# A macaron layer (MoE, linear attention, MoE): the order of the work between the shared units and the expert-tile loop

**Profile.** One profiled execution on the slowest core, in us unless ns is written; L12 is line 12 of the kernel. 1 busy time (PEld: TensorE's weight loads), 2 busy tenths in 40 slices (PEclk: granted clock), 3 DMA queues, 4 the chain that ended last, 5 costly groups with the idle time before them and its releaser, 6 DMA issues.

```text
span 461.8 us, 9139 instructions
## 1 busy us (share of the span) xinstructions
PE 426.9 (92%) x2288; PEld 330.4 (72%) x2293; DVE 278.0 (60%) x875; ACT 213.9 (46%) x581; POOL 193.0 (42%) x212
## 2 busy tenths in 40 slices
PE   7998956999999999997987998999999999999997
PEld 3755634898888998553567975655679999999855
DVE  6759666566655666396396655534246666666554
ACT  3374660466555666151746542111036665666510
POOL 3278720244444444490054414777004444444530
PEclk9599979899999999997998997999999999999999
DMA  8999960465768442840000009994214444444174
GB/s 262 378 409 231 333 202 29 177 211 192 258 233 301 145 129 92 309 165 0 0 1 0 2 15 405 404 327 145 81 51 128 142 136 133 131 139 131 72 295 172
DMA packets 37376, 80.41 MB, mean 174 GB/s; under 512 B 5680, under 2 KB 27056, under 8 KB 35824
## 3 DMA queue, kind: packets, MB, share of 16 engines
q1 hardware_dynamic: 29744, 58.07, 37.5%
q0 software_dynamic: 7584, 21.77, 12.6%
HBM read 44.28 MB, written 35.54 MB: 173 GB/s over the span
## 4 chain that ended last, share of the span: by engine, by line
PE 79%; DVE 9%; issue 4%; POOL 3%; ACT 2%; DMA 2%; DVEq 0%; SPq 0%
PE ps L464 8%; PE ps L488 8%; PE ps L521 7%; PE ps L517 7%; PE ps L518 6%; PE ps L469 6%; PE ps L500 5%; PE ps L529 4%; PE ps L644 4%; PE ps L547 3%; POOL WR L1032 3%; PE ps L549 2%; PE ps L548 2%; PE ps L553 2%; PE ps L551 2%
## 5 line engine op out<-in xcount | busy, mean ns | idle before, releaser
L989 POOL DMA_INDIRECT results<-ar,idx x94 | 90.1, 959 | 151.8 <-ACT ar L814 148.6
L981 POOL DMA_INDIRECT slots<-XR,pos x64 | 64.9, 1013 | 45.6 <-DVE pos L1167 26.7
L1207 DVE SCALAR_TENSOR_TENSOR ar<-ps,XR,ar 128x176 f32<-128x176 f32 x94 | 37.7, 401 | 65.7 <-ACT ar L803 65.7
L517 PE MATMUL ps<-WH,xt 128*128 x188 | 62.9, 335 | 1.6 <-ACT xt L798 1.5
L518 PE MATMUL ps<-WL,xt 128*128 x188 | 61.1, 325 | 0.0
L803 ACT ACTIVATE ar<-ps 128x176 f32<-128x176 f32 x94 | 29.9, 318 | 67.2 <-PE ps L521 67.2
L488 PE MATMUL ps<-WS,ar 128*128 128x256 f32 (+1 forms) x192 | 48.1, 397 | 7.7 <-issue 5.3
L488 PEld LDWEIGHTS ps<-WS,ar 128*128 128x128 f32 (+1 forms) x192 | 37.4, 198 | 22.8 <-issue 14.3
L521 PE MATMUL ps<-WH,xl 128*128 x188 | 46.6, 329 | 3.0 <-DVE xl L1224 2.9
L464 PE MATMUL ps<-XT,WS 128*128 128x512 f32 x96 | 48.4, 629 | 0.0
L1224 DVE TENSOR_TENSOR xl<-ps,xt 128x256 fp32r<-128x256 f32 x94 | 39.9, 424 | 12.5 <-ACT xt L798 5.5
(11 more groups left out here) (163 smaller groups left out, 842.0 us busy)
## 6 DMA issues: line engine op xcount, KB each, us to landing
XR<-slots SPq DMA_DIRECT2D x94, 144.0 KB, 2.5
WR<-results SPq DMA_DIRECT2D x16, 512.0 KB, 6.8
WR<-w SPq DMA_DIRECT2D x4, 1408.0 KB, 16.0
wl<-WL SPq DMA_DIRECT2D x4, 1408.0 KB, 5.8
WL<-wl SPq DMA_DIRECT2D x4, 1408.0 KB, 12.0
slots<-zeros SPq DMA_DIRECT2D x33, 144.0 KB, 5.9
W2R<-w2a SPq DMA_DIRECT2D x1, 2048.0 KB, 23.0
w2l<-W2L SPq DMA_DIRECT2D x1, 2048.0 KB, 7.2
```

Of the source, the lines that this page charges most:

```text
L517: pe.matmul(to, token, WH[:, bass.ds(e, 1), k, :].rearrange("p a n -> p (a n)"), start=k == 0, stop=False)
L981: pool.indirect_dma_start(out=slots_dram[:, :], out_offset=bass.IndirectOffsetOnAxis(ap=pos[:, t, r:r + 1], axis=0), in_=XR[:, t, :], in_o ...
L989: pool.indirect_dma_start(out=results_dram[:, :], out_offset=bass.IndirectOffsetOnAxis(ap=idx[:, i:i + 1], axis=0), in_=ys[i % NY], in_off ...
```

**Timings so far.**

| what | value |
|---|---|
| median of 3 runs | 462.16 us (462.12 to 462.64) |
| the profiled execution | 463.61 us, span 461.8 us |
| TensorE busy | 426.9 us (92%), granted clock 0.956 in the mean |
| VectorE, ScalarE, GpSimd busy | 278.0 (60%), 213.9 (46%), 193.0 us (42%) |
| HBM | 44.28 MB read, 35.54 MB written |

**Reference program.**

```python
def ffn(x, gate_w, sgate_w, w13, w2, shared_gate_up_w, shared_down_w):   # 16 experts, 4 of them for each token
    shared = _silu_and_mul(x @ shared_gate_up_w.T) @ shared_down_w.T     # 704 hidden channels
    shared = shared * sigmoid(x @ sgate_w.T)
    routing_weights = softmax(x @ gate_w.T)
    topk_w, topk_ids = top_k(routing_weights, 4)
    def body(acc, ew):
        w13_e, w2_e, e = ew
        coef = sum(where(topk_ids == e, topk_w, 0.0), axis=-1)
        h = _silu_and_mul(x @ w13_e.T)                                   # 176 hidden channels
        return acc + (h @ w2_e.T) * coef[:, None], None
    return shared + scan(body, zeros, (w13, w2, arange(16)))

x = x + 0.5 * ffn(layernorm(x), ...)
x = x + attention(layernorm(x), ...)
x = x + 0.5 * ffn(layernorm(x), ...)                                     # the same weights
```

**Patch.** W2's second block (`w2b`) is loaded ahead of its first (`w2a`). It is parted in two portions, behind units 4 and 5, instead of as a whole behind unit 6; the first block is rounded behind unit 6 instead of unit 5. The ranks of the second half of the tokens come ahead of the second unit on TensorE. On VectorE, `tables` and the first half's sums move two units and one unit back in the first pass, and the second half's sums go from ahead of the loop into its first turn, in both passes. Of the fillers ahead of the loop, the group of 6 becomes one of 8 in the first pass, the group of 18 goes in the second, and the eight behind the first turn of slots become three. In the last adding up, TensorE takes two tiles instead of four, and GpSimd and VectorE the other two.

```diff
@@ constants
 W2_STEP, W2B_STEP = 4, 2
-ROUNDED2, PARTED2 = 5, 6
+ROUNDED2 = 6
+PARTED2 = {4: range(0, 4), 5: range(4, NE // W2B_STEP)}
...
+        SUMMED = NT - 2
+
         def by_tensor(f, t):
-            return f == 1 and t >= NT // 2
+            return f == 1 and t >= SUMMED
...
-            return 2 * NT + 3 * min(t + 1, NT // 2) + max(t + 1 - NT // 2, 0)
+            return 2 * NT + 3 * min(t + 1, SUMMED) + max(t + 1 - SUMMED, 0)
@@ def _(sp):
-            sp.dma_start(W2R[:, :, :], w2a).then_inc(s_w2, 16)
 
             sp.wait_ge(s_w2z, 1)
             for at in (0, RB):
                 sp.dma_start(W2Q[at:at + FB, :, :], w2b).then_inc(s_w2q, 16)
+            sp.dma_start(W2R[:, :, :], w2a).then_inc(s_w2, 16)
@@ def _(pe): ffn
                     unit_in(0, 0)
-                    unit_in(0, 1)
 
                     pe.wait_ge(s_pos, 1)
                     ranks(0, 1)
+                    unit_in(0, 1)
                     unit_out(0, 0)
                     unit_in(0, 2)
...
                 unit_out(f, FRONT[f] - 1)
 
-                keep_warm((6, 18)[f], 6)
+                if f == 0:
+                    keep_warm(8, 6)
                 pe.wait_ge(s_tab, f + 1)
                 e = [None] * TL
                 e[0] = expert(0)
                 slot_turn(f, 0)
-                keep_warm(8, 6)
+                keep_warm(3, 6)
@@ def _(act):
             def part2(u):
+                for n in PARTED2.get(u, ()):
+
+                    if n == 0:
+                        act.wait_ge(s_w2q, 32)
+                        act.wait_ge(s_last, 1)
+                    some = slice(n * W2B_STEP, (n + 1) * W2B_STEP)
+                    wait(act, s_w2d, n - 1)
+                    act.activation(ps[RB:P, 2 + n % 2, :].rearrange("p (e n) -> p e n", n=D), W2Q[RB:P, some, :], ACT.Copy).then_inc(s_w2t, 1)
+                    act.wait_ge(s_w2t, n + 1)
+                    act.activation(W2B[:, some, :], W2Q[:, some, :], ACT.Copy).then_inc(s_w2b, 1)
                 if u == ROUNDED2:
...
-                if u == PARTED2:
...
@@ def _(dve):
             def part2(u):
 
-                if u == PARTED2:
-                    for n in range(NE // W2B_STEP):
...
+                for n in PARTED2.get(u, ()):
...
@@ slots
                     if i < TL:
                         twice(i)
+                    if i == 0:
+                        shared_sums(f, 1, FRONT[f])
                     if 1 <= i <= TL:
                         turned(i - 1)
@@ combine
                 if by_tensor(f, t):
-                    dve.wait_ge(s_cmb, t - NT // 2 + 1)
+                    dve.wait_ge(s_cmb, t - SUMMED + 1)
@@ ffn
                 for u in range(1, FRONT[f]):
                     unit(f, u)
-                    if u == 4:
-                        tables(f)
                     if f == 0:
                         part(u)
                         part2(u)
-                    if u == NJ:
+                    if u == (6, 4)[f]:
+                        tables(f)
+                    if u == (7, NJ)[f]:
                         shared_sums(f, 0, NJ)
-                shared_sums(f, 1, FRONT[f])
                 if f == 0:
                     part2a()
                 slots(f)
```

More of the change, by code:

```diff
@@ L832, in part2 @@
                         act.activation(W2H[:, e:e + W2_STEP, :], W2R[:, e:e + W2_STEP, :], ACT.Copy).then_inc(s_w2h, 1)
-                if u == PARTED2:
-                    act.wait_ge(s_w2q, 32)
-                    act.wait_ge(s_last, 1)
-                    for n in range(NE // W2B_STEP):
[L838 to L842, removed]
             def part(u):
@@ L1090, in part2 @@
             def part2(u):
-                if u == PARTED2:
[L1093 to L1098, removed]
+                for n in PARTED2.get(u, ()):
+                    some = slice(n * W2B_STEP, (n + 1) * W2B_STEP)
+                    dve.wait_ge(s_w2b, n + 1)
+                    dve.wait_ge(s_w2t, n + 1)
+                    dve.tensor_tensor(W2B[RB:P, some, :], ps[RB:P, 2 + n % 2, :].rearrange("p (e n) -> p e n", n=D),
+                                      W2B[RB:P, some, :].bitcast(F32), ALU.subtract).then_inc(s_w2d, 1)
             def part2a():
```

**Outcome.** The edit saved 2.7% of the run time.

| | kernel before | kernel changed |
|---|---|---|
| median of 10 runs (lowest to highest) | 462.54 us (456.96 to 467.89) | 449.57 us (446.26 to 452.12) |
| ratio | 1 | 0.9729, 95% interval 0.9689 to 0.9769 |
| a second comparison | 461.98 us (7 runs) | 445.79 us (4 runs, 442.03 to 451.25), ratio 0.9671 (0.9591 to 0.9751) |
| profiled execution, span | 463.61 us, 461.8 us | 447.25 us, 445.4 us |

The kernel is faster by 2.7% (13.0 us) in the first comparison and by 3.3% (16.2 us by the medians) in the second. A ratio is taken over the runs in the fast state alone and a median over all, so a ratio is not the quotient of two medians. They differ in the first pass, so the first is called profile A (445.4 us), and that of the second comparison profile B (440.2 us).

A forecast was written before the change was run, and what follows sets the result against it. The prediction took the hand-over from the shared units to the expert-tile loop, once per feed-forward pass, as the bound. Gains of 7.5 (first pass), 3.5 (second) and 1.6 us (end) sum to 12.6, giving 449.6 us, range 446.0 to 454.0.

The forecast's parts named there:

- The wait for W2's second block goes: First pass, ahead of the second half's down products: TensorE's 5.3 us standstill ends, since the block is parted during units 5 to 7.
- The new bound is the slot rows: First pass, loop start: slot loads begin at 65.25 us, about 3 us to land, correction products near 70.7, 8.5 us earlier.
- The first pass: First feed-forward pass up to the correction products: 8.5 us earlier, less 1.0 for sums in the loop, so 7.5 us gained.
- The sums inside the loop: VectorE's sums moved into the loop: 1.66 us on its first turn, charged 1.0 us; 0.9 us charged in the second pass.
- The fillers: Second pass, TensorE: 18 fillers and five of the later eight go, about 4.4 us, less 0.9 for sums: 3.5 us.
- The end: Last adding up: two more tiles leave TensorE, so VectorE ends at 458.0 us instead of 459.66, 1.6 us gained.
- the price of an add: Last adding up on VectorE: the forecast reckoned two tiles at 1.95 us and two at 1.0 us.
- The way to the other side: First pass: W2's first block lands late, rounding, unit 7 and parting slip over 13 us, about 463.5 us; chance of slower 0.02.
- The sum: Whole kernel: gains of 7.5, 3.5 and 1.6 us make 12.6 us, so 449.6 us.

**Why the prediction was right.**

**The main cause.** The change cut a chain in the first feed-forward pass: the parting of W2's second block, TensorE's down products that wait for it, VectorE's sums of them, the parting of W2's first block behind the sums, and the correction products of the first slot tile (the products with the rest that rounding its rows left, which VectorE has to make behind that parting). Before, TensorE stood for 5.3 us in that chain and the correction products began at 79.19 us; in two profiles of the changed kernel they began at 71.49 and 68.58. With the old order of W2 and the old place of the sums put back together, the rest of the change kept, the kernel took 457.52 us (0.9901 of before, 0.9857 to 0.9945), where the changed one takes 449.57 (0.9729, 0.9689 to 0.9769). So this pair is the larger part of the gain, about 8 of 13 us; the fewer fillers of the second pass (4.3 us by the traces) and the last adding up (0.8) are most of the rest. Put back singly they left 450.01 us (W2's order, with which the tables and the first half's sums went back too, 0.9756 of before, 0.9662 to 0.985) and 451.21 us (the sums, 0.9773, 0.968 to 0.9867), neither told apart from the changed kernel by its interval. In the traces, up to the first product with W2 and beside the second profile of the changed kernel, W2's order is worth 3.9 us, the sums 2.5 and the pair 7.9 (one profile each; beside the first profile it is 1.1, -0.4 and 5.1): once the chain is cut at one place, part of what lies ahead of the cut runs beside what lies behind it.

**The wait for W2's second block goes: held.** TensorE was to wait no more for that block ahead of the down products, and the first block's parting was no longer to stand behind a late sum. The wait is not in the changed kernel's waits. But its removal alone wouldn't have told the whole: with the old order of W2 and the new place of the sums the 5.27 us of standing came back, and the mark of the loop's start, the first correction product, came at 72.61 us and not near 79, since VectorE parted the first block meanwhile. The prediction named both parts, the late sum ahead of the parting too, but gave them no separate prices.

**The new bound is the slot rows: held in one profile of the changed kernel, not in the other.** The prediction put the last down product at 63 us, the end of the parting at 68, the first slot load at 65.25 and the correction product at 70.7. The second profile shows 63.56, 67.62, 64.59 and 68.58, with TensorE waiting 1.47 us for the rows; a third execution, with nothing but the second pass's fillers put back, shows the same (1.49 us, 68.66). The first shows 68.15, 70.54, 66.89 and 71.49: there W2's second block, loaded first, let ScalarE begin its parting only at 47.55 us, after a wait of 3.65 us (1.9 us in the second), and everything behind it slipped. TensorE waited 2.67 us for VectorE's product of unit 7, did its last down products in 3.66 us at a granted clock of 0.50 instead of 1.99 us at 1.00, and then had no pause up to the correction product: not the slot rows but its own list was the bound. With W2's order put back alone TensorE's list was the bound too (72.61 us), and with the ranks put back alone it was VectorE's parting, so three bounds lie close together here: the correction product began at 68.58, 71.49 and 69.39 us under them. Ahead of the load of the second block stand the loads of w13 in the same queue. That the landing is what varies is read from the profiles; no run took the load away.

**The first pass was sized too small.** 7.5 us were forecast for it; up to the first product with W2 it gave 8.6 and 11.4 us. In the second profile the slot rows were early: their load began at 64.59 us instead of 65.25, and they landed in 2.1 us where about 3 were reckoned. Two terms were off besides. The sums inside the loop were charged 1.0 and 0.9 us: in the second pass, where both kernels run at a granted clock of 1.00, the way from the first correction product to the first product with W2 grew from 4.98 to 5.39 us, so they cost 0.4. And the granted clock was left out. In the kernel before, TensorE stood or idled in much of the time from 62 to 82 us (it was busy for 0.00 of the 4 us from 62, 2.32 of those from 74 and 2.25 of those from 78), and the first slots then ran partly at the lower of its two levels (1.2 and 2.4 GHz):

```profile
82.00:86.00 4.00, 3.87 (x21) 3.45 (x20) 1.77 (x6) 1.95 (x6) 0.00 (x0) 0.64 0.27 74
```

(one stretch, its length, busy time and instructions of each engine, then the granted clock, DMA share and GB/s). The second profile of the changed kernel has 1.00 in all stretches from 62 to 90 us, and from the first correction product to the first one with W2 it took 5.28 us instead of 6.10, though the sums had come in between. The first profile has 1.00 from 70 to 80 us and took 5.18. What the clock alone gave back no run separates. The Trainium skill says the same of the two levels ("TensorE: Matmul & The Clock Gate", "What's actually happening"): it names an idle one at 1.2 GHz and a busy one at 2.4. The rows agree, with 0.64 as a mean over a stretch that had both (0.50 from 82.0 to 84.8, 1.00 from 85 to 86).

**The fillers: held.** 4.4 us were forecast less 0.9 for the sums, 3.5 in all; the way into the second loop gave 4.3. With 18 and 8 fillers put back it took 4.7 us more from the last down products to the first correction product, and the granted clock without them was 1.00 from 310 to 340 us anyway.

**The end: the direction held, the size was twice too large.** 1.6 us were forecast for the two tiles that go from TensorE to VectorE and GpSimd, 0.84 came. The step that was off is the price of an add: 0.455 us each, as the six adds of before went. VectorE's adds of the changed kernel (number, then the shortest, median and longest in ns, first and last start), and those of before:

```profile
L1261 DVE TENSOR_TENSOR X<-X,WR x9: 411/425/948, 433.9 to 438.5; 128x256 f32<-128x256 f32 x9
```

```profile
L1255 DVE TENSOR_TENSOR X<-X,WR x6: 410/425/426, 449.4 to 451.7; 128x256 f32<-128x256 f32 x6
```

Two of the nine took about 0.94 us instead of 0.42. They are the two that ran beside GpSimd's adds of pairs; its two rows of that time, and VectorE's from the chain of waits:

```profile
434.24 0.72 POOL L1037 TENSOR_TENSOR WR<-WR 128x256 f32<-128x256 f32 x1 [0.44 <-DMA WR<-results]
435.52 0.83 POOL L1037 TENSOR_TENSOR WR<-WR 128x256 f32<-128x256 f32 x1 [0.56 <-DMA WR<-results]
```

```profile
434.31 0.94 DVE X L1261
...
436.67 0.44 DVE X L1261
```

The other of the two, from the timeline:

```profile
435.69 0.95 DVE L1261 TENSOR_TENSOR X<-X,WR 128x256 f32<-128x256 f32 x1
```

The add that began at 434.31, while GpSimd's ran from 434.24 to 434.96, took 0.94; the one at 436.67, with GpSimd done, 0.44. The kernel before had the same in its first six adds (411 to 928 ns, beside adds of GpSimd), and none in the six from 449.4 on, which the prediction took as its price, because GpSimd had finished. The Trainium skill has a rule for it ("SBUF — State Buffer", "SBUF: two separate sides"): a VectorE instruction with two SBUF inputs and a GpSimd instruction that reads SBUF take turns at a shared pair of ports, and the later one is held until the other ends. The trace agrees nearly: 434.96 plus 0.42 is 435.38, and the held add ended at 435.25. The other one began 0.17 us behind GpSimd's second add and ended at 436.64, again 0.29 us behind its end.

**The ranks ahead of the second unit** got no price in the prediction, rightly so for this kernel: put back alone, the correction product began 0.8 us later, because the head start is spent waiting for loads: in the second profile ScalarE waited 1.9 us for W2's second block and TensorE 1.47 us for the slot rows, and with the ranks put back these waits were 0 and 0.39 us. (The median, 449.98 us, lies 4.2 us above the changed kernel's of the same comparison, but the intervals, 0.9678 to 0.9774 and 0.9591 to 0.9751, overlap.) With W2's order and the sums put back, ranks kept, it began at 75.62 instead of 79.19 us: there up to 3.6 us are theirs, since nothing else of the change stood on the way to that product.

**The way to the other side didn't come:** it was that W2's first block, now loaded last, would land too late. In the first profile it landed 26.6 us behind its issue at 26.67 us, so at 53.3, and ScalarE asked for it at 58.65.

**The sum** of 12.6 us lies beside measured 13.0 and 16.2 us; the second comparison's median, 445.79 us, lies just below the stated range of 446.0 to 454.0. That the sum met the first so closely is partly chance: the first pass and the fillers gave more than was forecast, the end less, and between the two comparisons of the same kernel lie 3 us.

**What to carry to other kernels.**

In this kernel a wait on the busiest engine was worth the time that it held up the next shared start, and no more. So follow the chain through the other engines to that start, and ask at each link whether cutting it there makes the rest run beside it. Here two cuts of one chain cost 0.3% and 0.4% of the time when undone singly and 1.7% when undone together (by single traces 3.9, 2.5 and 7.9 us); the single costs lie within the noise of the times, the pair's does not. So the pair needs a price of its own. When an elementwise row moves to an engine that runs beside GpSimd, take its duration from rows that also ran beside GpSimd, not from the quiet end of the kernel.

**What the runs showed of the hardware that was not expected.**

The same code in the same place varied by 7 us, and TensorE's granted clock with it. From unit 8 behind the first loop to the last units ahead of the second, which holds the attention, eight profiles took between 138.11 and 144.96 us. In order of their granted clock over that stretch, 0.99 went with 138.11 us (twice), 0.96 with 140.26, 0.95 with 141.51, 0.94 with 142.69 (the kernel before), 0.93 with 144.10, and 0.92 with 144.89 and 144.96. The slowest (the one with the sums put back) and the fastest (the second profile of the changed kernel), in the 60 us that begin 70 us behind unit 8:

```profile
246.15:306.15 60.00, 57.16 (x262) 40.82 (x263) 29.50 (x113) 17.50 (x59) 28.22 (x33) 0.89 0.60 228
```

```profile
243.47:303.47 60.00, 57.23 (x275) 39.40 (x275) 31.88 (x119) 17.25 (x57) 30.91 (x35) 1.00 0.62 238
```

The granted clock is 0.89 in one and 1.00 in the other. Why one execution keeps it and another doesn't was not settled. Differences of that size between single runs say nothing of a change, which is why the readings above go by stretches of the trace. In the first pass, too, the level differed between executions of the changed kernel: the same eight down products took 3.66 us at 0.50 in one and 1.99 us at 1.00 in the other.
